# A GRU with an int8 feed-forward layer: other layouts and another order for the loads and products before the first step, and another bias addition and store order in the last two steps

**Profile.** How to read it: one execution, slowest core, us unless ns; L and a number is a source line. 1 busy time by engine, 2 the same in 40 slices (tenths; PEclk the granted TensorE clock), 3 DMA queues, 4 the chain that set the end, 5 groups by cost and what they waited for, 6 DMA issues and landing times.

```text
span 660.8 us, 10603 instructions
## 1 busy us (share of the span) xinstructions
PE 646.1 (98%) x3423; PEld 364.8 (55%) x3454; DVE 506.2 (77%) x1106; ACT 152.8 (23%) x338; POOL 301.2 (46%) x366
## 2 busy tenths in 40 slices
PE   7999999999999999999999999999999999999996
PEld 4655555555655655555655655655555655655543
DVE  6679778777777887778787777887778787786676
ACT  6522212121221312212121221312212121211111
POOL 1882434553543644434553543644435543532224
PEclk9999999999999999999999999999999999999999
DMA  8620111021111102011020111102111020121111
GB/s 293 256 65 0 33 33 49 23 58 32 40 39 48 48 16 64 32 32 48 19 60 32 37 42 48 48 16 64 32 32 48 16 64 32 34 63 33 33 32 49
DMA packets 18960, 33.64 MB, mean 51 GB/s; under 512 B 3072, under 2 KB 4224, under 8 KB 18944
## 3 DMA queue, kind: packets, MB, share of 16 engines
q1 hardware_dynamic: 18784, 33.24, 17.1%
q10 hardware_dynamic: 160, 0.20, 0.1%
HBM read 25.03 MB, written 8.39 MB: 51 GB/s over the span
## 4 chain that ended last, share of the span: by engine, by line
PE 93%; DMA 2%; POOL 2%; issue 1%; SPq 1%; DVE 1%; ACT 0%; DVEq 0%
PE ps_rz L899 34%; PE ps_gi_rz L1002 20%; PE ps_n L906 16%; PE ps_gi_n L1002 9%; PE ps_ffn L923 4%; PE ps_gi_d L1002 3%; PE ps_hT L886 2%; PE ps_gi_rz L878 2%; PE ps_hT L915 1%; POOL wih L355 1%; DMA bias_rows<-biases 1%; DMA wih<-W_ih 1%; PE ps_gi_n L878 1%; PE ps_gi_rz L930 1%; SPq L279 0%
## 5 line engine op out<-in xcount | busy, mean ns | idle before, releaser
L899 PE MATMUL ps_rz<-whh_rz,hT 128*64 128x512 f32 x1024 | 233.8, 598 | 0.0
L422 POOL TENSOR_TENSOR zh<-rz,h 128x256 f32<-128x256 f32 x64 | 46.9, 732 | 310.7 <-ACT rz L511 310.7
L899 PEld LDWEIGHTS ps_rz<-whh_rz,hT 128*64 128x64 f32 x1024 | 67.8, 136 | 133.1 <-issue 110.0
L906 PE MATMUL ps_n<-whh_n,hT 128*64 128x256 f32 x1024 | 121.4, 379 | 0.0
L906 PEld LDWEIGHTS ps_n<-whh_n,hT 128*64 128x64 f32 x1024 | 73.5, 137 | 64.3 <-issue 36.5
L511 ACT ACTIVATE rz<-ps_rz 128x512 f32<-128x512 f32 x64 | 38.2, 597 | 244.8 <-DVE ps_rz L807 244.8
L807 DVE TENSOR_TENSOR ps_rz<-ps_rz,gi 128x512 f32<-128x512 f32 x64 | 44.8, 699 | 46.1 <-PE ps_rz L899 46.1
L471 ACT ACTIVATE hT<-ps_hT 128x256 f32<-128x256 f32 x64 | 24.5, 384 | 122.0 <-PE ps_hT L886 122.0
L1002 PE MATMUL ps_gi_rz<-wih_hi,x_hi 128*128 128x512 f32 x112 | 49.9, 445 | 0.0
L517 ACT ACTIVATE ps_n<-ps_n 128x256 f32<-128x256 f32 x64 | 23.6, 368 | 111.9 <-DVE ps_n L825 111.9
L350 POOL TENSOR_TENSOR x_lo<-x_raw,x_hi 128x512 fp32r<-128x512 f32 x31 | 40.0, 1291 | 12.6 <-ACT x_hi L460 12.6
(11 more groups left out here) (165 smaller groups left out, 1088.7 us busy)
## 6 DMA issues: line engine op xcount, KB each, us to landing
x_raw<-x_cols SPq DMA_DIRECT2D x31, 256.0 KB, 2.5
x_tok<-x SPq DMA_DIRECT2D x62, 128.0 KB, 2.6
out<-y_tok SPq DMA_DIRECT2D x61, 128.0 KB, 2.3
wih<-W_ih SPq DMA_DIRECT2D x12, 256.0 KB, 6.1
whh_rz<-W_hh_rz SPq DMA_DIRECT2D x4, 512.0 KB, 8.9
whh_n<-W_hh_n SPq DMA_DIRECT2D x2, 512.0 KB, 9.8
bias_rows<-biases SPq DMA_DIRECT2D x1, 768.0 KB, 6.8
x_raw<-x_cols SPq DMA_DIRECT2D x2, 128.0 KB, 3.3
```

The lines of the kernel that those rows point to most:

```text
L422: pool.tensor_tensor(zh[:], rz[:, HALF:RZ], h[:, s % 2], ALU.mult).then_inc(zh_ready, 1)
L899: last = pe.matmul(ps_rz[half * B:(half + 1) * B, :], hT[:, slot, 2 * j + kh], whh_rz[:, i, half * RZ:(half + 1) * RZ], start=(i == 0), st ...
L906: last = pe.matmul(ps_n[half * B:(half + 1) * B, 0:HALF], hT[:, slot, 2 * j + kh], whh_n[:, i, half * HALF:(half + 1) * HALF], start=(i == ...
```

**Old kernel.**

| what | value |
|---|---|
| time, median of 3 runs | 662.4 us (661.65 to 663.17) |
| profiled execution | 662.6 us, span 660.8 us |
| TensorE busy | 646.1 us, 98% of the span |
| VectorE, GpSimd, ScalarE busy | 77%, 46%, 23% |
| granted TensorE clock | 9 tenths or more in each of the 40 slices |
| n products of the steps (L906) | 121.4 us in 1024 records, 16 records (8 products) a step |
| bias load | 768 KB, 6.8 us from issue to landing |
| loads in the first 40 us | 9.32 MB; in slices of 1 us 236 GB/s in the third, 265 to 434 from the fourth to the 27th |

**Task.**

```
# x: 64 x 64 x 512 f32 (batch, time, features), h0: 64 x 512
gi = x_t @ W_ih + b_ih            # 512 x 1536
gh = h @ W_hh + b_hh
r, z = sigmoid(i_r + h_r), sigmoid(i_z + h_z)
n = tanh(i_n + r * h_n)
h = (1 - z) * n + z * h           # 64 steps, one after the other
scale = max(absmax(h), eps) / 127 # per token
q = clip(round(h / scale)) to int8
ffn = (q @ weight.T) * scale * w_scale + bias, rounded to f16
out = x + ffn
```

**Patch.** W_ih, W_hh_rz and W_hh_n lie in DRAM so that each piece that is loaded is one contiguous block. The biases come as two rows, loaded by ScalarE's queue into a part of `gi`; TensorE spreads them over the partitions by products with columns of the identity (and so adds the two for r and z), and VectorE copies them to `bias_all`. ScalarE runs a Sigmoid on one column first. The products of pair 1 stand among those of pair 0 from the sixth piece on, and x of pair 1 is loaded after the fourth piece instead of the tenth. In the last two steps two products put b_hn into `ps_n` ahead of the n products, and VectorE's addition of it is left out. The stores of steps T-4 and T-3 are issued before those of step T-1.

```
-        bias_rows = sb("bias_rows", [P, 2, 3 * HALF])
+        bias_all = sb("bias_all", [P, 4 * HALF])
+        bias_rzn, bias_hn = bias_all[:, 0:3 * HALF], bias_all[:, 3 * HALF:]
+        bias_rows = gi[0:2, 1].rearrange("p t c -> p (t c)")
-        WARM = 7
+        WARM = 4
+        def has_bias_in_psum(t):
+            return isinstance(t, int) and t >= T - 2
 # SyncE
-                sp.dma_start(wih[:, i, k], W_ih[:, (i * K + k) * RZ:(i * K + k + 1) * RZ])...
+                sp.dma_start(wih[:, i, k], W_ih[i, k])...
-                if piece == 9:
+                if piece == 3:
                     load_x(1, 1)
-            sp.dma_start(bias_rows[:].rearrange("p v c -> p (v c)"), biases[:])...
-                sp.dma_start(whh_rz[:, i], W_hh_rz[:, i * N0:(i + 1) * N0])...
+                sp.dma_start(whh_rz[:, i], W_hh_rz[i])...
-                             W_hh_n[:, 2 * j * RZ:(2 * j + 2) * RZ])...
+                sp.dma_start(whh_n[:, 2 * j:2 * j + 2]..., W_hh_n[j])...
 # end of SyncE: the store of T - 1 (first half) comes after that of T - 4
 # GpSimd
-            pool.wait_ge(biases_loaded, 16)
-            pool.tensor_tensor(bias_rzn[:, 0:RZ], bias_rzn[:, 0:RZ], bias_hh[:, 0:RZ], ALU.add)...
 # ScalarE
+            act.dma_start(bias_rows, biases[:]).then_inc(biases_loaded, 16)
+            act.wait_ge(ones_ready, 1)
+            act.activation(inv_wide[:, 0:1], ones[:, 0:1], ACT.Sigmoid).then_inc(table_ready, 1)
-                if piece == 9:
+                if piece == 4:
                     split_x_hi(1, 1)
 # end of ScalarE: the store of T - 1 (second half) comes after that of T - 3
 # VectorE
+                if piece == 2:
+                    dve.wait_ge(biases_spread, 2)
+                    dve.tensor_copy(bias_all[:, 0:RZ], ps_rz[:]).then_inc(biases_ready, 1)
+                    dve.tensor_copy(bias_all[:, RZ:], ps_n[:]).then_inc(biases_ready, 1)
-            for i in (2, 0, 1):
+            for i in range(3):
                 take_gi(0, 0, i)
+                    if has_bias_in_psum(t):
+                        dve.wait_ge(rz_ready, t + 1)
+                        dve.tensor_tensor(gate, ps_n[:, 0:HALF], rz[:, 0:HALF], ALU.mult)...
 # TensorE
+            def hn_bias(t_next):
+                pe.wait_ge(h_ready, t_next)
+                for half in range(2):
+                    pe.matmul(ps_n[half * B:(half + 1) * B, 0:HALF],
+                              ident[:, half * B:half * B + 1].broadcast_to([P, B]), bias_hn, start=True, stop=False)
+            def second_gi(n):
+                k, i = n // 2, n % 2
+                if n == 0:
+                    pe.wait_ge(x_lo_ready, 1)
+                for part, (xs, ws) in enumerate(PARTS):
+                    last = pe.matmul((ps_ffn, ps_gi_d)[i][:], xs[:, 1, k], ws[:, k, i * RZ:(i + 1) * RZ], ...)
+            def spread_biases():
+                def rows_of(bank_, cols, vec, first, final):
+                    for half in range(2):
+                        last = pe.matmul(bank_[half * B:(half + 1) * B, cols],
+                                         ident[0:2, half:half + 1].broadcast_to([2, B]), vec, start=first, stop=final)
+                    return last
+                ...
+                pe.wait_ge(biases_loaded, 16)
+                rows_of(ps_rz, slice(0, RZ), bias_rows[:, in_rz], True, False)
+                rows_of(ps_rz, slice(0, RZ), bias_rows[:, hh_rz], False, True).then_inc(biases_spread, 1)
+                rows_of(ps_n, slice(0, HALF), bias_rows[:, in_n], True, True)
+                rows_of(ps_n, slice(HALF, RZ), bias_rows[:, hh_n], True, True).then_inc(biases_spread, 1)
+            spread_biases()                      # after the WARM products, before the first piece
+                if 5 <= piece < 11:
+                    second_gi(piece - 5)         # after the products of the piece
-            gi_matmuls(1, 1, 0, range(K))
-            gi_matmuls(1, 1, 1, range(K))
+            second_gi(6)
+            second_gi(7)
+                    if isinstance(t, int) and has_bias_in_psum(t + 1):
+                        hn_bias(t + 1)           # at the end of step t
```

More of the change, by code:

```diff
@@ L50, in gru_int8_kernel @@
         ffn_w = sb("ffn_w", [P, K, D], BF16)
-        bias_rows = sb("bias_rows", [P, 2, 3 * HALF])
-        bias_rzn, bias_hh = bias_rows[:, 0], bias_rows[:, 1]
-        bias_hn = bias_hh[:, RZ:]
+        bias_all = sb("bias_all", [P, 4 * HALF])
+        bias_rzn, bias_hn = bias_all[:, 0:3 * HALF], bias_all[:, 3 * HALF:]
         warm = sb("warm", [P, 4 * P], BF16)
@@ L138, in gru_int8_kernel @@
         biases_ready, ffn_w_ready = sem("biases_ready"), sem("ffn_w_ready")
+        biases_spread, table_ready = sem("biases_spread"), sem("table_ready")
         wih_hi_ready, wih_lo_ready = sem("wih_hi_ready"), sem("wih_lo_ready")
@@ L278, in _ @@
             for piece, (k, i) in enumerate(PIECES):
-                sp.dma_start(wih[:, i, k], W_ih[:, (i * K + k) * RZ:(i * K + k + 1) * RZ]).then_inc(wih_loaded[piece], 16)
+                sp.dma_start(wih[:, i, k], W_ih[i, k]).then_inc(wih_loaded[piece], 16)
                 if piece == 1:
                     load_x0(1)
-                if piece == 9:
+                if piece == 3:
                     load_x(1, 1)
@@ L285, in _ @@
             sp.dma_start(h[:, 0], h0[:]).then_inc(h0_loaded, 16)
-            sp.dma_start(bias_rows[:].rearrange("p v c -> p (v c)"), biases[:]).then_inc(biases_loaded, 16)
             for i in range(K):
-                sp.dma_start(whh_rz[:, i], W_hh_rz[:, i * N0:(i + 1) * N0]).then_inc(whh_rz_loaded[i], 16)
+                sp.dma_start(whh_rz[:, i], W_hh_rz[i]).then_inc(whh_rz_loaded[i], 16)
             for j in range(2):
-                sp.dma_start(whh_n[:, 2 * j:2 * j + 2].rearrange("p k n -> p (k n)"),
-                             W_hh_n[:, 2 * j * RZ:(2 * j + 2) * RZ]).then_inc(whh_n_loaded[j], 16)
+                sp.dma_start(whh_n[:, 2 * j:2 * j + 2].rearrange("p k n -> p (k n)"), W_hh_n[j]).then_inc(whh_n_loaded[j], 16)
             load_x(2, 0)
@@ L326, in _ @@
             steps(sp, body)
[L327 to L331, removed]
+            sp.wait_ge(tail0_y_ready, 1)
+            for half in range(2):
+                sp.dma_start(out_steps[T - 2, :, half * HALF:(half + 1) * HALF], tail_y[HEADS[half], 0]
+                             ).then_inc(tail_stored, 16)
             sp.wait_ge(last_y_ready, 1)
             sp.dma_start(out_steps[T - 4], y_tok[0:B, 0]).then_inc(tail_stored, 16)
+            sp.wait_ge(tail1_y_ready, 1)
+            sp.dma_start(out_steps[T - 1, :, 0:HALF], tail_y[HEADS[0], 1]).then_inc(tail_stored, 16)
             sp.wait_ge(y_stored[0], 32 * (PAIRS // 2 - 1))
@@ L357, in _ @@
             split_x_lo(1, 1)
-            pool.wait_ge(biases_loaded, 16)
-            pool.tensor_tensor(bias_rzn[:, 0:RZ], bias_rzn[:, 0:RZ], bias_hh[:, 0:RZ], ALU.add
-                               ).then_inc(biases_ready, 1)
             pool.wait_ge(wih_lo_ready, len(PIECES))
@@ L495, in _ @@
             split_t_hi(T3, 1)
-            act.wait_ge(biases_ready, 1)
+            act.wait_ge(biases_ready, 2)
             for half, tile in enumerate((bias_first, bias_step)):
@@ L533, in body @@
                         copy_qT(1, ps_hT)
+                        act.wait_ge(last_y_ready, 1)
+                        act.dma_start(out_steps[T - 3], y_tok[B:P, 0]).then_inc(tail_stored, 16)
                         act.wait_ge(tail1_y_ready, 1)
                         act.dma_start(out_steps[T - 1, :, HALF:], tail_y[HEADS[1], 1]).then_inc(tail_stored, 16)
-                        act.wait_ge(last_y_ready, 1)
-                        act.dma_start(out_steps[T - 3], y_tok[B:P, 0]).then_inc(tail_stored, 16)
                         continue
@@ L562, in _ @@
                                   ).then_inc(wih_lo_ready, 1)
-            dve.wait_ge(biases_ready, 1)
+            dve.wait_ge(biases_ready, 2)
             def take_gi(p, ps, i):
@@ L812, in body @@
                     dve.wait_ge(n_done, t + 1)
[L813 to L817, removed]
+                    if has_bias_in_psum(t):
+                        dve.wait_ge(rz_ready, t + 1)
+                        dve.tensor_tensor(gate, ps_n[:, 0:HALF], rz[:, 0:HALF], ALU.mult).then_inc(r_hn_ready, 1)
+                    else:
+                        dve.tensor_tensor(gate, ps_n[:, 0:HALF], bias_hn, ALU.add
+                                          ).then_inc(hn_b_ready, 1)
+                        dve.wait_ge(hn_b_ready, t + 1)
+                        dve.wait_ge(rz_ready, t + 1)
+                        dve.tensor_tensor(gate, gate, rz[:, 0:HALF], ALU.mult).then_inc(r_hn_ready, 1)
                     dve.wait_ge(r_hn_ready, t + 1)
@@ L890, in _, with h_products @@
             chunks = [(j, half, 2 * half + j) for j in range(2) for half in range(2)]
-            def h_products(slot, first):
+            def hn_bias(t_next):
+                pe.wait_ge(h_ready, t_next)
```

(37 more changed lines are left out.)

**After the run.** The edit hardly moved the run time (+0.12%).

The changed kernel takes 663.1 us, the median of 22 runs (662.45 to 663.97); the kernel before took 662.29 us in 22 runs beside it (661.29 to 663.84). The ratio is 1.0012, with a 95% interval of 1.0006 to 1.0017. That is a change of under 0.2%, on the slower side; 659.0 us had been forecast.

A forecast was written before the change was run, and what follows sets the result against it. TensorE was taken to bind the long middle, left unchanged. Start 2.3 us (1.7 - 0.3 + 0.6, plus 0.3 for contiguous pieces), last two steps 0.4 and stores 0.7 sum to 3.4, so 659.0 us, range 656.8 to 661.0.

The forecast's parts named there:

- The spreading of the biases on TensorE: Start: estimated at 2.8 us, falling before and between the first pieces where TensorE waits for weights; 0.3 us charged.
- Packing pair 1's products among pair 0's: Start: pair 1's products packed with the remaining pieces' 21 end at 21.0, so step 0 starts 1.7 us earlier.
- GpSimd and the table load: Start: GpSimd no longer waits for the bias load and the table load goes; together they held h back 0.6 us.
- The last two steps: End: each loses a 0.46 us bias addition and gains two products, 0.47, half hidden; 0.4 us saved over both.
- The stores: End: with the two stores that are ready first sent first, the last issue ends near 657.75; 0.7 us saved.
- Contiguous pieces: Start: weight pieces arrive a little sooner from contiguous memory; 0.3 us saved.
- The strongest way to a slower kernel: Start: pieces load no faster than 236 GB/s, last recurrent weights land 4.6 us late, giving 665.9 us; slower 0.04.

**Why the prediction was wrong.**

- **Main cause.** The spreading of the biases on TensorE was forecast at 2.8 us, and only 0.3 of it was charged, because the rest was to fall into TensorE's waits for the weight pieces. It took 5.3 us, all on the path, at TensorE's lower level of 1.2 GHz, and the first nine products of the weight pieces behind it ran at that level as well, 0.43 us apart instead of 0.23. So the first step started at 24.69 us, not at 21.0 to 21.3 (before: 22.68). With the spreading left out (biases taken as zero, VectorE's copies from it gone too) the kernel took 660.88 us, 0.9967 of the kernel before, where the whole change took 1.0012: the spreading costs 3.0 us. The step that failed is this term, 0.3 charged and 3.0 measured, and under it the assumption that the filling runs at the full rate and hides in TensorE's waits. With twelve full-width products of as many columns in its place TensorE was as busy, reached the full rate ahead of the pieces, and the first step started at 21.54. The lower level is not peculiar to the spreading: with four warm-up products and no spreading the products also came 0.43 apart until about 11 us, but partly behind waits for the pieces. Why these products leave the level low stays open; they have two rows and 64 columns.
- **What the clock rows bear out.** The Trainium skill, "TensorE: Matmul & The Clock Gate", section "Part 1: The HAM clock gate", says that TensorE stands at 1.2 GHz by default and that activity releases it to 2.4 GHz. The trace agrees on the two levels (0.43 and 0.23 us for 512 columns) and on the default. The page also says that the clock is set by how busy TensorE has been lately; the profile's busy share does not tell the level here: in the changed kernel TensorE is busy without a gap from 1.47 us, and the spacing stayed at 0.43 until about 12.6.
- **Packing pair 1's products among pair 0's** was to save 1.7 us. In the changed kernel it shows no gain: put back behind them, the kernel took 663.35 us against 663.1. The gain was to come out of TensorE's waits for the pieces, and the spreading had turned those into a backlog. The 1.7 was also read too high. The product at 10.09 us in the kernel before was taken for the first of the sixth weight piece; it writes `ps_gi_rz`, and 11 products stand ahead of it, so it belongs to the fifth (the sixth is the first to write `ps_gi_n` behind it, at 10.89). So 25 products were left and not 21, and the packed work ends at 10.09 + 5.6 + 5.8 + 0.4 = 21.9 (an estimate from the same rows), 0.8 earlier and not 1.7. Without the spreading the first step started at 22.66 with four warm-up products, 23.70 with seven and 21.54 with sixteen, against 22.68 before; what the packing alone is worth there was not tried.
- **GpSimd and the table load** came out about as forecast. From the first step's start to the second's it is 9.25 us where it was 9.99, 0.74 saved against 0.6 forecast. GpSimd's differences start at 17.19 instead of 19.85 and no longer bind. The two were not tried singly. The table load took 1.28 us in the trace; the Trainium skill, "ScalarE: Activation LUTs", section "What ACT_TABLE_LOAD costs", gives about 1283 ns for the load, which agrees, and about 1380 ns of drain with it, which no row here shows: in the kernel before ScalarE's previous operation ends at 26.86, the load begins at 26.88 and the Sigmoid follows at 28.18.
- **The last two steps** were to gain 0.4 us by leaving out VectorE's addition of b_hn, and lost 0.4: 23.69 us instead of 23.29 from the transposes ahead of step T-2 to the start of the last VectorE operation, and 23.29 again with the addition put back alone. The forecast took the addition to be on the path in both steps. It was in step T-2 (0.44 us of VectorE at 639.61 in the chain of the kernel before), and there its absence pays for the products. The row that the forecast read, at 648.80, is of step T-1, and there TensorE's own stream was the path: its feed-forward products and warm products run back to back up to the tail's transposes, so products put in front of the step push the end back. Nor were the products half hidden: they took 0.58 us on the path, not 0.47, and in step T-1 hT was copied by 644.44 while the r and z products began at 645.03, behind them.
- **The stores** were right and a little better: 3.8 us from the last VectorE operation to the end became 2.65, 1.1 saved against 0.7. The six other profiles with the new order had 2.7 to 3.0. The old order was not put back in a run of its own.
- **Contiguous pieces.** The strongest way to a slower kernel, slower loads, did not happen: the recurrent r and z weights landed 5.1 us after issue (median) instead of 8.9. It gave no time either, as TensorE held the chain; the 0.3 us that the forecast gave it had no row behind it and no run shows it. How much of it is the layout and how much the missing 768 KB of biases was not tried.

Put together: the start lost 1.27 us to the second step, the last two steps lost 0.40, and the stores gave 1.1 back, so a change that was to save 3.4 us shows as +0.5 in the spans of the two profiles and as 1.0012 in the times.

**What to carry to other kernels.**

Before you fill idle TensorE time ahead of a stage, look at the shape of the filling and at the level that TensorE runs at there: products of two rows by 64 columns took twice the estimated time here, and the full-width products behind them came slowly too. Read TensorE's level at the start of a kernel from the distance of equal products, and measure a wide filling of as many columns to tell the cost of the streaming from that of the narrow products. Before you price an operation that goes away, look whether its row, in that very step, is on the chain. An operation moved from VectorE to TensorE in a tail gains only where TensorE's own stream is not what the tail waits for.

**What the runs showed of the hardware that was not expected.**

- TensorE, busy without a gap from 1.47 us, stayed at 0.43 us for 512 columns until about 12.6 us when 16 narrow records (2 rows, 64 columns, f32) stood between its four warm-up products and the full ones. With 16 full products ahead and no narrow ones it was at 0.23 from 7.5 on; with four and none, and TensorE waiting in between, at 0.43 until about 11.
- The level also fell back: with seven warm-up products the narrow ones ran at the full rate (2.7 us for all), and the full products behind them went from 0.26 at 7.5 us to 0.43 from 7.8 to 11, with TensorE busy throughout. Behind 5.3 us of a step's products (128 rows, 64 columns, f32) it did not fall: 0.23 from 30.34 on.
- The same kernel's times can fall into groups: with seven warm-up products the 12 lie near 661.5, 663.9 and 665.2 us. That the level at the start differs between them is likely and not shown.
- The column of the granted clock reads 1.00 in the changed kernel's first stretches of one microsecond, in which the spacing is that of 1.2 GHz. Where the level fell after a rise, with seven warm-up products, it reads 0.50 (8 to 11 us).
